# Last period of a graph attention layer: masking half of the score units in PSUM, and moving the denominators, contexts and output projection behind the loop

## The chip, the cores and the metric

The kernel runs on the 8 cores of one Trainium2 chip. Each core does one eighth of the target rows, with no communication between the cores. The time is the device time in microseconds (us) of the slowest core.

## What is computed

The layer is one block of masked attention and a feed-forward part over 4096 nodes of width 512, with 8 heads of 64. `x` are the sources, `h_target` the targets, and `adj` (4096 x 4096, about one entry in 128 set) says which source a target may see.

```
hs, ht = layer_norm(x), layer_norm(h_target)
q = (ht @ Wq + bq) / 8;  k = hs @ Wk + bk;  v = hs @ Wv + bv
logits = where(adj != 0, q . k per head, -1e30)
ctx = softmax(logits) . v
ht = layer_norm(ht + ctx @ Wo + bo)
out = layer_norm(x + ht + gelu(ht @ W1) @ W2)
```

All is float32. Most products are made of three matmuls on split numbers (high by high, low by high, high by low).

## The kernel before

Each core keeps its 512 targets in the free dimension. The 4096 sources are walked in 8 periods of 512. A period has 16 units: a unit is one pair of heads (`m`, 0 to 3) and one tile of 128 sources (`j`, 0 to 3), so 128 units in all, numbered by `u`. Units 112 to 127 are the last period; below they are called units 0 to 15 of it.

A unit is worked on by three engines in turn:

- TensorE, `scores(u)` (line 2268): six matmuls, two heads beside each other in the array, into the two banks of `s_ps`.
- ScalarE (line 1772, or 1776 in two halves): exp of the two banks into a slot of `prob`, a ring of four slots.
- VectorE, `mask(u)` (line 1945): the slot times the 0/1 bytes of `edge`; then `add_probs(u)` (line 1964): the slot is added to the running sums in `sums`, from which the softmax denominators come.
- TensorE, `products(u)` (line 2279): the masked slot times `v` into `acc_ps`, two units later.

There is one pair of score banks, so `scores(u + 1)` waits for the exp of unit `u`. In periods 0 to 6 TensorE projects the keys and values of the next period (lines 2216 and 2198, into the two banks of `w_ps`) between the scores of a unit and of the next. In the last period there is nothing left to project but one block of keys behind unit 0. In its place the end of the attention is spread over the loop, by hand: `after` in `fast_plan` puts `denominators(m)` (line 2293: 16 one-column matmul passes per head pair, which sum `sums` over the partitions) and `spread_inverse(m)` (line 2302: the reciprocals are spread over the partitions) between scores, and `attention_out(0, 0)` and `(0, 1)` (line 2321, the product with Wo) are behind units 12 and 14. For each head pair the chain is: denominators (D) on TensorE, a copy by ScalarE (line 1701), reciprocal on VectorE (line 1968), spread (B) on TensorE, a copy by ScalarE (line 1703), `context` on VectorE (line 1973), a high part by ScalarE (line 1709), a low part by VectorE (line 1978), then `attention_out`. Wo is split in the last period too, the high part by ScalarE (line 1716) and the low part by GpSimd (line 1599).

After the loop `attention_out` goes over the head pairs in the outer and the four target tiles `q` in the inner loop. `residual(q)` (line 2078) and a layer norm on VectorE follow for each tile, then a transpose (H, line 2155) on TensorE, and the feed-forward part, whose weights ScalarE (`split`, line 1800) and GpSimd (line 1602) split in turn. Each engine runs its instructions in the order written; they meet by semaphores.

```
def scores(u):
    ...
    if u > 0:
        pe.wait_ge(exp_ok, 2 * u)
```

```
for u in range(0, len(units), 2):
    scores(u)
    ...
    if u in after:
        (denominators if after[u][0] == "D" else spread_inverse)(after[u][1])
    scores(u + 1)
    ...
    for v in (u - 2, u - 1):
        if v >= 0:
            products(v)
```

Of the kernel before, what the change touches and what calls it, by code (L numbers as in the profile page):

```python
# [19 lines left out]
ALU = mybir.AluOpType  # L20
# [10 lines left out]
P = 128  # L31
# [1121 lines left out]
def fast_plan():  # L1153

    tasks, bank, fill, after = [], {}, {}, {}
# [35 lines left out]
    return tasks, bank, fill, after  # L1191
# [58 lines left out]
def fast(nc, io, scr, mem):  # L1250
# [5 lines left out]
    tasks, bank, fill, after = fast_plan()  # L1256
# [48 lines left out]
    def task_bank(task):  # L1305

        b = bank[task]
        return w_ps[:, b] if b < 2 else acc_ps[:, b - 2]
# [13 lines left out]
    ht_in, xt_in = ([sem(f"{n}{q}") for q in range(QT)] for n in ("ht_in", "xt_in"))  # L1322
    z_in = [sem(f"z_in{i}") for i in range(HEAD_X)]
    w_in = [[sem(f"w{n}{half}_in") for half in range(2)] for n in WEIGHTS]
    raw_in = [sem(f"raw_in{i}") for i in range(4)]
# [19 lines left out]
    edge_ok, scores_ok, exp_ok, prob_ok, pv_ok, added = (sem(n) for n in ("edge_ok", "scores_ok", "exp_ok", "prob_ok", "pv_ok", "added"))  # L1345
    top_row_ok, top_ok, top_turned, top_all, shift_ok = (sem(n) for n in ("top_row_ok", "top_ok", "top_turned", "top_all", "shift_ok"))
# [41 lines left out]
    def done_tasks(u):  # L1388

        at = u if u % 2 == 0 and u not in apart else u - 1 if u - 1 in apart else None  # L1390
        both, parts = fill.get(at, ((), ()))
        return (list(both) if 1 in parts else []) + ([after[u]] if u in after else [])
# [34 lines left out]
    def sync(sp):  # L1427
# [44 lines left out]
        sp.dma_start(ht[:, 0], ht_rows[0]).then_inc(ht_in[0], 16)  # L1472
        for i, name in enumerate(("ln1_scale", "ln1_bias")):
            sp.dma_start(mem["rows"][0:1, i], io[name].unsqueeze(0)).then_inc(ln1_in, 16)
        for q in range(1, QT):
            sp.dma_start(ht[:, q], ht_rows[q]).then_inc(ht_in[q], 16)
# [79 lines left out]
    def gpsimd(pool):  # L1556
# [60 lines left out]
    def scalar(act):  # L1617
# [66 lines left out]
        def take(task):  # L1684
# [15 lines left out]
            elif task[0] == "D":  # L1700
                act.copy(den[:, task[1]], result[:, 0:2 * QT].rearrange("p (q h) -> p q h", q=QT)).then_inc(act_took, 1)
# [3 lines left out]
        def context(m, q=None):

            cols = slice(0, T) if q is None else slice(q * P, (q + 1) * P)
            act.wait_ge(ctx_raw_ok, m + 1 + (q or 0))
            act.activation(ctx[0][:, m, cols], sums[:, m, 1, cols], ACT.Identity, bias=bv[:, m:m + 1]).then_inc(ctx_ok, 1)
# [51 lines left out]
        for u, (p, m, j) in enumerate(units):  # L1761
# [26 lines left out]
            if p == LAST and u % UNITS in (0, 4):  # L1788
                out_weights_hi(u % UNITS // 4)
            if p == LAST and u % UNITS in (10, 14):  # L1790
                context(u % UNITS // 4 - 2)

        act.activation(mem["warm"][:], nm[:, 0:1], ACT.Gelu_apprx_tanh)
        def split(f):
            act.wait_ge(raw_in[f // 4], 16)
# [5 lines left out]

        take(("B", PAIRS - 2))
        split(0)
        split(1)
        context(2)
        take(("D", PAIRS - 1))
        take(("B", PAIRS - 1))
        for q in range(QT):
            context(PAIRS - 1, q)
# [14 lines left out]
    def vector(dve):  # L1824
        def moments(n, q):

            i = QT * n + q + 1
            dve.wait_ge(*(ht_in[q], 16) if n == 0 else (h1_ok if n == 1 else y_ok, q + 1))
# [119 lines left out]
        def add_probs(u):  # L1948
# [4 lines left out]
            dve.wait_ge(prob_ok, u + 1)  # L1953
# [12 lines left out]
        def inverse_den(m):  # L1966
            dve.wait_ge(act_took, place["D", m] + 1)
            dve.reciprocal(rden[:, m], den[:, m]).then_inc(rden_ok, 1)

        def context(m, q=None):  # L1970
            cols = slice(0, T) if q is None else slice(q * P, (q + 1) * P)
            dve.wait_ge(act_took, place["B", m] + 1)
            dve.tensor_tensor(sums[:, m, 1, cols], acc_ps[:, m, cols], sums[:, m, 0, cols], ALU.mult).then_inc(ctx_raw_ok, 1)

        def context_lo(m, q=None):
            cols = slice(0, T) if q is None else slice(q * P, (q + 1) * P)
            dve.wait_ge(ctx_ok, m + 1 + (q or 0))
# [56 lines left out]
        for u, (p, m, j) in enumerate(units):  # L2034
# [5 lines left out]
            mask(u)  # L2040
            if u != len(units) - 2:
                if u == len(units) - 1:
                    add_probs(u - 1)
                add_probs(u)
# [19 lines left out]
            if p == LAST and at in (7, 11, 14):  # L2064
                inverse_den((at - 7) // 3)
            if p == LAST and at in (9, 13):
                context((at - 9) // 4)
            if p == LAST and at in (11, 15):
                context_lo((at - 11) // 4)
        context(2)  # L2070
        inverse_den(PAIRS - 1)
        context_lo(2)

# [7 lines left out]
        for q in range(QT):  # L2081
            context(PAIRS - 1, q)
        for q in range(QT):
            context_lo(PAIRS - 1, q)
# [58 lines left out]
    def tensor(pe):  # L2143
# [113 lines left out]
        def scores(u):  # L2257
# [5 lines left out]
            if u > 0:  # L2263
                pe.wait_ge(exp_ok, 2 * u)
            for i, (b, q) in enumerate(((0, q_hi), (1, q_hi), (0, q_lo))):
                for h in range(2):
                    rows = slice(h * HD, (h + 1) * HD)
                    last = pe.matmul(s_ps[:, h], kst[rows, m, b, j * P:(j + 1) * P], q[rows, m], start=(i == 0), stop=(i == 2))  # L2268
# [3 lines left out]
        def products(u):  # L2272

            p, m, j = units[u]
            pe.wait_ge(prob_ok, u + 1)
# [12 lines left out]
        def denominators(m):  # L2288
            pe.wait_ge(added, last_add(m))
            result = free_bank(("D", m))  # L2290
            for q in range(QT):
                for h in range(2):
                    last = pe.matmul(result[:, 2 * q + h:2 * q + h + 1], sums[:, m, h, q * P:(q + 1) * P], ones[:, 0:1], start=True, stop=True)  # L2293
            last.then_inc(filled, 1)

        def spread_inverse(m):

            pe.wait_ge(rden_ok, m + 1)
# [13 lines left out]
        def attention_out(m, q):  # L2312
            pe.wait_ge(ctx_lo_ok, m + 1 + (q if m == PAIRS - 1 else 0))
# [194 lines left out]
```

## Time and profile before

| | |
|---|---|
| median of 3 runs (lowest, highest) | 607.79 us (606.96, 609.17) |
| span of the profiled execution, slowest core | 607.4 us (cores 603.0 to 607.4) |
| TensorE matmuls busy | 563.0 us, 93% |
| VectorE busy | 471.6 us, 78% |
| ScalarE busy | 307.9 us, 51% |
| GpSimd busy | 76.2 us, 13% |

The profile is of one execution, on its slowest core. "Busy" is the sum of the instructions' durations on an engine; a TensorE that is busy need not run at its full clock. The granted clock (PEclk) is given as a share of the full 2.4 GHz; 0.50 is the lower level of 1.2 GHz. In a timeline each row is a start, a duration, the engine, the line, the operation, what it writes and reads, how many instructions are merged, and in brackets how long the engine sat idle before and who ended that.

### The profile page before, as it was taken

What the parts mean: (1) busy time and instruction counts of PE and PEld (TensorE: products, weight loads), DVE (VectorE), ACT (ScalarE), POOL (GpSimd) and SP (SyncE); (2) the same over time, 40 slices, a digit from 0 to 9 for tenths busy, and PEclk for the clock granted to TensorE, in tenths of its full rate; (3) what the DMA queues carried; (4) which work ended last, traced back from release to release, by engine and by line L of the source; (5) the groups of instructions that cost most, each with busy time, mean ns of one, the idle gap of its engine ahead of it and who ended that gap; (6) DMA issues with size and microseconds to landing.
All of it is one profiled execution on the core that took longest, in us unless ns stands there. A gap on an engine that the chain in (4) does not pass through costs nothing.

```text
span 607.4 us, 9348 instructions; the slowest of 8 cores (603.0 to 607.4 us)
## 1 busy us (share of the span) xinstructions
PE 563.0 (93%) x3559; PEld 373.8 (62%) x3559; DVE 471.6 (78%) x560; ACT 307.9 (51%) x393; POOL 76.2 (13%) x60
## 2 busy tenths in 40 slices
PE   3898899999999999999999999999889978999992
PEld 1666457666656656666666566665344657888871
DVE  5867787699999989989999998887878686344434
ACT  2575445656565655656655665555456523333420
POOL 2320000000001001000100100000110124344411
PEclk9999999999999999999999999999878898999997
DMA  7852254323313313131331111210620136000002
GB/s 235 251 141 70 20 153 57 107 56 68 90 35 90 41 55 116 3 89 53 71 88 34 39 4 36 61 44 2 195 83 0 21 113 214 1 0 1 1 1 73
DMA packets 35789, 42.67 MB, mean 70 GB/s; under 512 B 17347, under 2 KB 17347, under 8 KB 35738
## 3 DMA queue, kind: packets, MB, share of 16 engines
q1 hardware_dynamic: 35738, 42.01, 25.8%
q8 instruction: 30, 0.49, 0.3%
q14 instruction: 21, 0.17, 0.1%
HBM read 40.72 MB, written 1.11 MB: 69 GB/s over the span
## 4 chain that ended last, share of the span: by engine, by line
PE 84%; DVE 7%; ACT 4%; issue 3%; DMA 0%; ACTq 0%; POOLq 0%; SPq 0%; POOL 0%; DVEq 0%
PE f_w_ps L2216 26%; PE f_acc_ps L2279 17%; PE f_s_ps L2268 16%; PE f_acc_ps L2384 8%; PE f_acc_ps L2394 3%; PE f_w_ps L2198 3%; PE f_s_ps L2394 3%; ACT f_prob L1772 2%; PE f_w_ps L2189 1%; DVE f_prob L1945 1%; PE f_w_ps L2293 1%; PE f_acc_ps L2321 1%; PE f_acc_ps L2237 1%; DVE f_stats L1831 1%; ACT f_prob L1776 1%
## 5 line engine op out<-in xcount | busy, mean ns | idle before, releaser
L1772 ACT ACTIVATE f_prob<-f_s_ps,f_top,f_x_scale 128x1024 f32<-128x1024 f32 x114 | 137.6, 1207 | 121.4 <-PE f_s_ps L2268 100.7
L1945 DVE TENSOR_TENSOR f_prob<-f_prob,f_edge 128x1024 f32<-128x1024 f32 x128 | 157.6, 1231 | 42.0 <-ACT f_prob L1772 34.7
L2216 PE MATMUL f_w_ps<-f_wkv,f_zt 64*128 64x512 f32 x768 | 180.6, 389 | 0.0
L2216 PE MATMUL f_w_ps<-f_zt,f_wkv 64*128 64x512 f32 x720 | 174.8, 389 | 0.0
L1964 DVE TENSOR_TENSOR f_sums<-f_sums,f_prob 128x1024 f32<-128x1024 f32 x120 | 149.0, 1242 | 4.2
L2216 PEld LDWEIGHTS f_w_ps<-f_zt,f_wkv 64*128 64x128 f32 x720 | 132.3, 184 | 16.9 <-DVE f_kst L1922 0.3
L2216 PEld LDWEIGHTS f_w_ps<-f_wkv,f_zt 64*128 64x128 f32 x768 | 136.7, 184 | 8.7
L2268 PE MATMUL f_s_ps<-f_q,f_kst 64*128 64x512 f32 x768 | 119.7, 413 | 11.5 <-ACT f_prob L1772 6.9
L2279 PE MATMUL f_acc_ps<-f_prob,f_v 128*64 128x512 f32 x512 | 130.1, 631 | 0.0
L2268 PEld LDWEIGHTS f_s_ps<-f_q,f_kst 64*128 64x128 f32 x768 | 69.6, 186 | 74.0 <-ACT f_prob L1772 27.6
L2279 PEld LDWEIGHTS f_acc_ps<-f_prob,f_v 128*64 128x64 f32 x512 | 32.3, 141 | 62.3 <-issue 56.4
L2106 DVE TENSOR_TENSOR f_hg<-f_prob,f_hg 128x512 fp32r<-128x512 f32 x16 | 28.1, 1759 | 47.0 <-ACT f_hg L1820 47.0
L2384 PE MATMUL f_acc_ps<-f_hg,f_w 128*128 128x512 f32 (+1 forms) x216 | 48.3, 378 | 3.6 <-DVE f_hg L1918 3.6
L1579 POOL TENSOR_TENSOR f_x_rstd<-f_x_var,f_minus_half 128x4 f32<-128x4 f32 x8 | 13.8, 1724 | 295.2 <-DVE f_x_var L1872 295.2
L1602 POOL TENSOR_TENSOR f_w<-f_w_raw,f_w 128x1024 fp32r<-128x1024 f32 x16 | 38.3, 2399 | 82.1 <-ACT f_w L1800 82.1
L2384 PEld LDWEIGHTS f_acc_ps<-f_hg,f_w 128*128 128x128 f32 x216 | 39.1, 201 | 10.7 <-DVE f_hg L1918 4.2
L1800 ACT CAST f_w<-f_w_raw 128x1024 fp32r<-128x1024 f32 x16 | 16.7, 1049 | 42.8 <-PE f_s_ps L2394 41.6
L1693 ACT CAST f_kst<-f_w_ps 128x512 fp32r<-128x512 f32 x32 | 18.7, 584 | 34.7 <-PE f_w_ps L2189 34.7
L1776 ACT ACTIVATE f_prob<-f_s_ps,f_top,f_x_scale 128x512 f32<-128x512 f32 x28 | 20.3, 774 | 19.9 <-PE f_s_ps L2268 19.8
L1633 ACT ACTIVATE f_zt<-f_xt,f_cols 128x512 fp32r<-128x512 f32 x32 | 22.3, 715 | 8.8 <-PE f_w_ps L2189 8.8
L2394 PE MATMUL f_acc_ps<-f_w,f_hg 128*128 128x512 f32 x96 | 24.4, 391 | 0.5 <-DVE f_hg L2106 0.5
L1922 DVE TENSOR_TENSOR f_kst<-f_w_ps,f_kst 128x512 fp32r<-128x512 f32 x32 | 22.0, 686 | 3.4 <-ACT f_kst L1693 3.2
(133 smaller groups left out, 476.5 us busy)
## 6 DMA issues: line engine op xcount, KB each, us to landing
f_xt<-in_xt SPq DMA_DIRECT2D x32, 256.0 KB, 4.4
f_adj<-in_adj_t SPq DMA_DIRECT2D x16, 512.0 KB, 4.4
f_w_raw<-in_w SPq DMA_DIRECT2D x4, 2048.0 KB, 13.5
f_z<-in_x SPq DMA_DIRECT2D x28, 256.0 KB, 2.7
f_ht<-in_h_target SPq DMA_DIRECT2D x4, 256.0 KB, 4.1
f_sums<-in_Wq SPq DMA_DIRECT2D x2, 512.0 KB, 6.8
f_v<-in_x SPq DMA_DIRECT2D x1, 1024.0 KB, 10.3
f_sums<-in_Wk SPq DMA_DIRECT2D x2, 512.0 KB, 13.9
```

Source lines behind the costliest of these rows:

```text
L1602: pool.tensor_tensor(w12[:, f % WR, 1], raw(f), w12[:, f % WR, 0].bitcast(F32), ALU.subtract).then_inc(f_lo_ok, 1)
L1633: act.activation(zt[c % 2][0][:, k], xt[:, k], ACT.Copy, scale=scale_col[:, k:k + 1]).then_inc(x_hi_ok, 1)
L1772: act.activation(prob[:, u % PR], s_ps[:], ACT.Exp, bias=top[:, 3, m:m + 1], scale=scale).then_inc(exp_ok, 2)
L1776: act.activation(prob[:, u % PR, h], s_ps[:, h], ACT.Exp, bias=top[:, 3, m:m + 1], scale=scale).then_inc(exp_ok, 1)
L1945: dve.tensor_tensor(prob[:, u % PR], prob[:, u % PR], edge[:, p % 2, j].unsqueeze(1).broadcast_to([P, 2, T]), ALU.mult).then_inc(prob_ok, 1)
L1964: dve.tensor_tensor(sums[:, m], first, prob[:, u % PR], ALU.add).then_inc(added, 1)
L2106: dve.tensor_tensor(g_lo[:, f % GR], g32[:, f % 2], g_hi[:, f % GR].bitcast(F32), ALU.subtract).then_inc(g_lo_ok, 1)
L2216: last = pe.matmul(task_bank(task), x, y, start=((part, k, i) == (0, 0, 0)), stop=False)
L2268: last = pe.matmul(s_ps[:, h], kst[rows, m, b, j * P:(j + 1) * P], q[rows, m], start=(i == 0), stop=(i == 2))
L2279: last = pe.matmul(acc_ps[rows, m], v_sb[:, p % 2, j, m * P + h * HD:m * P + (h + 1) * HD], prob[:, u % PR, h], start=((p, j) == (0, 0)), ...
L2384: last = pe.matmul(up_bank(f)[:, targets], w12[:, f % WR, b, cols], h2t[a][:, k, targets], start=(k == 0 and i == 0), stop=(k == KT - 1 an ...
L2394: last = pe.matmul(attn_bank(q), g[:, f % GR, cols], w12[:, f % WR, b, D:], start=(f == 0 and i == 0), stop=(f == FT - 1 and i == 2))
```

## The change

- In the last period the odd units (`seeded`) are no longer masked after the exp. Before their scores are made, ScalarE writes into their banks 0 where there is an edge and -1e30 where there is none (`seed`), out of the bytes of `edge`. The scores are accumulated on top (their first matmul no longer starts a new sum), and the exp gives 0 where there is no edge. VectorE's `mask` falls away for these 8 units; `products` and `add_probs` wait for the exp instead.
- The odd units from 3 on have their scores in the two banks of `w_ps`, which are free by then; the even units and unit 1 stay in `s_ps`. A unit waits for the exp of the unit before it in the same banks.
- The seed of unit 1 follows the exp of unit 0 on ScalarE; the seed of each later odd unit follows the exp of the odd unit before it.
- The exp of the last period's units is one instruction over both banks, where it was two halves.
- `after` is gone: denominators, spreads, contexts, and `attention_out` are all behind the loop. The denominators of head pairs 0 to 2 are one task of 48 passes, in a bank of `s_ps`, ahead of the products of units 14 and 15; those of head pair 3 are a second one, between the spreads of pairs 1 and 2.
- `attention_out` does target tiles 0 and 1 over all head pairs first, then tiles 2 and 3. The last context is no longer cut in four.
- Wo's high part moves on ScalarE from the loop to behind it. Its low part moves from GpSimd to VectorE, behind the loop.
- The semaphores of the `h_target` and of the feed-forward weights' loads are shared (`ht_w12_in`).

The diff, cut to its core:

```diff
@@ fast_plan
-    for at in (6, 8, 10, 12, 14):
-        u = UNITS * (NC - 1) + at
-        after[u] = ("D", (at - 6) // 4) if at % 4 == 2 else ("B", (at - 8) // 4)
-        put(after[u], 1)
-    for task in (("B", PAIRS - 2), ("D", PAIRS - 1), ("B", PAIRS - 1)):
-        put(task, 1)
+    for task, b in ((("D", 0), 6), (("B", 0), 0), (("B", 1), 1), (("D", 1), 6), (("B", 2), 0), (("B", 3), 1)):
+        put(task, b)
@@ fast
+    def seeded(u):
+        return u > UNITS * LAST and u % 2 == 1
+    def score_banks(u):
+        return w_ps if seeded(u) and u > UNITS * LAST + 1 else s_ps
+    def wait_prob(eng, u):
+        if seeded(u):
+            eng.wait_ge(exp_ok, 2 * u + 2)
+        else:
+            eng.wait_ge(prob_ok, mask_at[u])
@@ gpsimd
-        for half, parts in enumerate(W_HALF):
-            pool.wait_ge(w_hi_ok, 2 * len(WEIGHTS) + half + 1)
-            pool.tensor_tensor(wo[1][:, parts], wo_raw[:, parts], wo[0][:, parts].bitcast(F32), ALU.subtract).then_inc(w_lo_ok["pool"], 1)
@@ scalar
+        def seed(u):
+            p, m, j = units[u]
+            before = banks_before(u)
+            act.wait_ge(edge_ok, 2 * p + j // 2 + 1)
+            if before is None:
+                wait_taken(act, ("K", LAST, PAIRS - 1))
+                wait_taken(act, ("V", LAST, PAIRS - 1))
+            else:
+                act.wait_ge(exp_ok, 2 * before + 2)
+            act.activation(score_banks(u)[:], edge[:, p % 2, j].unsqueeze(1).broadcast_to([P, 2, T]), ACT.Copy,
+                           bias=NEG, scale=-NEG).then_inc(seed_ok, 1)
...
-            if u in fill or u - 1 in fill or p < LAST:
-                act.wait_ge(scores_ok, 2 * u + 2)
-                act.activation(prob[:, u % PR], s_ps[:], ACT.Exp, bias=top[:, 3, m:m + 1], scale=scale).then_inc(exp_ok, 2)
-            else:
-                for h in range(2):
-                    act.wait_ge(scores_ok, 2 * u + h + 1)
-                    act.activation(prob[:, u % PR, h], s_ps[:, h], ACT.Exp, bias=top[:, 3, m:m + 1], scale=scale).then_inc(exp_ok, 1)
+            act.wait_ge(scores_ok, 2 * u + 2)
+            act.activation(prob[:, u % PR], score_banks(u)[:], ACT.Exp, bias=top[:, 3, m:m + 1], scale=scale).then_inc(exp_ok, 2)
+            if u == UNITS * LAST:
+                seed(u + 1)
+            elif seeded(u) and u + 2 < len(units):
+                seed(u + 2)
...
-        take(("B", PAIRS - 2))
+        out_weights_hi(0)
+        out_weights_hi(1)
+        take(("D", 0))
         split(0)
+        take(("B", 0))
+        take(("B", 1))
+        context(0)
+        take(("D", 1))
+        context(1)
+        take(("B", 2))
+        take(("B", 3))
+        context(2)
+        context(3)
         split(1)
@@ vector
-            mask(u)
...
+            if not seeded(u):
+                mask(u)
+            add_probs(u)
...
+        out_weights_lo(0)
+        inverse_den(("D", 0))
+        out_weights_lo(1)
+        context(0)
+        context(1)
+        context_lo(0)
+        inverse_den(("D", 1))
+        context_lo(1)
         context(2)
-        inverse_den(PAIRS - 1)
+        context(3)
         context_lo(2)
+        context_lo(3)
@@ tensor
-            if u > 0:
-                pe.wait_ge(exp_ok, 2 * u)
+            if seeded(u):
+                pe.wait_ge(seed_ok, seed_at[u])
+            elif u > 0:
+                pe.wait_ge(exp_ok, 2 * banks_before(u) + 2)
...
+                    last = pe.matmul(score_banks(u)[:, h], kst[rows, m, b, j * P:(j + 1) * P], q[rows, m],
+                                     start=(i == 0 and not seeded(u)), stop=(i == 2), skip_group_check=seeded(u))
...
-            if u in after:
-                (denominators if after[u][0] == "D" else spread_inverse)(after[u][1])
...
-            if u == len(units) - 4:
-                attention_out(0, 0)
-            if u == len(units) - 2:
-                attention_out(0, 1)
-        spread_inverse(PAIRS - 2)
+        denominators(("D", 0))
         products(len(units) - 2)
         products(len(units) - 1)
-        attention_out(0, 2)
-        attention_out(0, 3)
-        denominators(PAIRS - 1)
-        for q in range(QT):
-            attention_out(1, q)
-        spread_inverse(PAIRS - 1)
-        for m in (2, 3):
-            for q in range(QT):
+        spread_inverse(0)
+        spread_inverse(1)
+        denominators(("D", 1))
+        spread_inverse(2)
+        spread_inverse(3)
+        for m in range(PAIRS - 1):
+            for q in range(2):
+                attention_out(m, q)
+        for q in range(2):
+            attention_out(PAIRS - 1, q)
+        for q in range(2, QT):
+            for m in range(PAIRS):
                 attention_out(m, q)
```

## Rows read from the trace of the kernel before

**Rows 1.** The page's busy time, share of the span and instructions of each engine.

```profile
PE 563.0 (93%) x3559; PEld 373.8 (62%) x3559; DVE 471.6 (78%) x560; ACT 307.9 (51%) x393; POOL 76.2 (13%) x60
```

**Rows 2.** Busy time by stretches (columns as named in the first line).

```profile
core 7: us, PE busy (x) PEld busy (x) DVE busy (x) ACT busy (x) POOL busy (x), PEclk, DMA share, GB/s
...
360.00:420.00 60.00, 60.00 (x426) 37.95 (x426) 50.10 (x45) 33.36 (x35) 0.00 (x0) 1.00 0.12 36
420.00:450.00 30.00, 26.61 (x137) 13.07 (x133) 25.73 (x21) 15.13 (x20) 4.89 (x2) 0.86 0.44 141
450.00:480.00 30.00, 28.84 (x165) 14.12 (x165) 24.16 (x25) 17.18 (x26) 0.00 (x0) 0.85 0.00 1
```

**Rows 3.** The chain that ended last, 420 to 515 us: start, duration, engine and line.

```profile
422.30 0.68 PE f_s_ps L2268 x6
...
456.46 1.87 PE f_acc_ps L2279 x8
...
459.24 1.88 PE f_w_ps L2293 x16
461.11 0.89 PE f_s_ps L2268 x6
462.01 3.26 PE f_acc_ps L2279 x8
...
479.80 1.02 PE f_w_ps L2302 x16
...
491.30 1.36 PE f_s_ps L2321 x6
```

**Rows 4.** Timeline of the last period: mask, add, and a wait of ScalarE.

```profile
458.13 1.22 DVE L1945 TENSOR_TENSOR f_prob<-f_prob,f_edge 128x1024 f32<-128x1024 f32 x1
...
459.39 1.22 DVE L1964 TENSOR_TENSOR f_sums<-f_sums,f_prob 128x1024 f32<-128x1024 f32 x1
...
466.52 1.45 ACT L1776 ACTIVATE f_prob<-f_s_ps,f_top,f_x_scale 128x512 f32<-128x512 f32 x2 [2.95 <-PE f_s_ps L2268]
```

**Rows 5.** Busy time in stretches of 2 us, columns as in rows 2.

```profile
460.00:462.00 2.00, 2.00 (x18) 1.58 (x20) 2.00 (x3) 1.62 (x4) 0.00 (x0) 1.00 0.00 0
462.00:464.00 2.00, 2.00 (x8) 0.62 (x8) 1.90 (x3) 1.45 (x2) 0.00 (x0) 0.58 0.00 0
464.00:466.00 2.00, 2.00 (x8) 0.69 (x6) 1.97 (x2) 0.00 (x0) 0.00 (x0) 0.56 0.00 0
466.00:468.00 2.00, 1.43 (x20) 0.85 (x16) 0.89 (x3) 1.48 (x3) 0.00 (x0) 1.00 0.00 0
```

**Rows 6.** ScalarE's groups by line and shape: busy us, mean ns, idle before.

```profile
L1772 ACT ACTIVATE f_prob<-f_s_ps,f_top,f_x_scale 128x1024 f32<-128x1024 f32 x114 | 137.6, 1207 | 121.4 <-PE f_s_ps L2268 100.7 <-DVE f_top L1938 20.7
...
L1730 ACT ACTIVATE f_edge<-f_adj 128x1024 uint8<-128x1024 f32 x16 | 16.7, 1046 | 0.1
```

**Rows 7.** Timeline of the start of the last period.

```profile
428.65 1.19 PE L2268 MATMUL f_s_ps<-f_q,f_kst 64*128 64x512 f32 x6
...
429.66 1.05 ACT L1716 CAST f_zt<-f_xt 128x1024 fp32r<-128x1024 f32 x1
...
429.77 1.94 PE L2279 MATMUL f_acc_ps<-f_prob,f_v 128*64 128x512 f32 x8
...
430.79 2.37 POOL L1599 TENSOR_TENSOR f_zt<-f_xt,f_zt 128x1024 fp32r<-128x1024 f32 x1 [88.16 <-ACT f_zt L1716]
...
431.92 2.32 DVE L1945 TENSOR_TENSOR f_prob<-f_prob,f_edge 128x1024 f32<-128x1024 f32 x1 [1.43 <-ACT f_prob L1772]
...
432.96 1.45 ACT L1776 ACTIVATE f_prob<-f_s_ps,f_top,f_x_scale 128x512 f32<-128x512 f32 x2 [1.15 <-PE f_s_ps L2268]
```

**Rows 8.** Timeline of the end of the last period and of the attention.

```profile
475.54 1.45 ACT L1776 ACTIVATE f_prob<-f_s_ps,f_top,f_x_scale 128x512 f32<-128x512 f32 x2 [0.18 <-PE f_s_ps L2268]
...
480.87 0.59 ACT L1703 COPY f_sums<-f_w_ps 128x512 f32<-128x512 f32 x1 [2.37 <-PE f_w_ps L2302]
...
493.37 0.69 DVE L2078 TENSOR_TENSOR f_ht<-f_acc_ps,f_ht 128x512 f32<-128x512 f32 x1 [1.00 <-PE f_acc_ps L2321]
...
498.97 1.58 PE L2155 MATMUL f_w_ps<-f_ident,f_ht 128*128 128x128 f32 x8 [3.59 <-DVE f_ht L1848]
```

More of the change, by code:

```diff
@@ L1153, in fast_plan @@
 def fast_plan():
-    tasks, bank, fill, after = [], {}, {}, {}
+    tasks, bank, fill = [], {}, {}
     def put(task, b):
@@ L1255, in fast @@
     LOWER, UPPER = slice(0, HD), slice(HD, P)
-    tasks, bank, fill, after = fast_plan()
+    tasks, bank, fill = fast_plan()
     place = {task: i for i, task in enumerate(tasks)}
@@ L1321, in fast @@
         "mask_in", "ln1_in", "cols_in", "late_in", "adj_in", "whole_x_in"))
-    ht_in, xt_in = ([sem(f"{n}{q}") for q in range(QT)] for n in ("ht_in", "xt_in"))
+    ht_w12_in, xt_in = ([sem(f"{n}{q}") for q in range(QT)] for n in ("ht_w12_in", "xt_in"))
     z_in = [sem(f"z_in{i}") for i in range(HEAD_X)]
     w_in = [[sem(f"w{n}{half}_in") for half in range(2)] for n in WEIGHTS]
-    raw_in = [sem(f"raw_in{i}") for i in range(4)]
     rank_dma = sem("rank_dma")
@@ L1368, in fast, with banks_before, pair_of @@
             add_at[u] = add_at[u + 1]
+    def seeded(u):
+        return u > UNITS * LAST and u % 2 == 1
+    def score_banks(u):
+        return w_ps if seeded(u) and u > UNITS * LAST + 1 else s_ps
+    def banks_before(u):
+        return next((v for v in range(u - 1, -1, -1) if score_banks(v) is score_banks(u)), None)
+    mask_at, seed_at, masks, seeds = {}, {}, 0, 0
+    for u in range(UNITS * NC):
+        masks += not seeded(u)
+        seeds += seeded(u)
+        mask_at[u], seed_at[u] = masks, seeds
+    def wait_prob(eng, u):
[3 more added lines that the diff above has]
+            eng.wait_ge(prob_ok, mask_at[u])
+    def pair_of(task):
+        return slice(0, PAIRS - 1) if task[1] == 0 else slice(PAIRS - 1, PAIRS)
     def last_add(m):
@@ L1391, in done_tasks @@
         both, parts = fill.get(at, ((), ()))
-        return (list(both) if 1 in parts else []) + ([after[u]] if u in after else [])
+        return list(both) if 1 in parts else []
     def x_tiles(u):
@@ L1700, in take, with context @@
             elif task[0] == "D":
[L1701 removed]
+                to = den[:, pair_of(task)].rearrange("p m q h -> p (m q h)")
+                act.copy(to, result[:, 0:to.shape[1]]).then_inc(act_took, 1)
             else:
                 act.copy(sums[:, task[1], 0], result).then_inc(act_took, 1)
[L1705 to L1709, printed above, removed]
+        def seed(u):
[9 more added lines that the diff above has]
+                           bias=NEG, scale=-NEG).then_inc(seed_ok, 1)
+        def context(m):
+            act.wait_ge(ctx_raw_ok, m + 1)
+            act.activation(ctx[0][:, m], sums[:, m, 1], ACT.Identity, bias=bv[:, m:m + 1]).then_inc(ctx_ok, 1)
         def out_weights_hi(half):
@@ L2286, in turn_tops, with denominators @@
             pe.transpose(tops_ps, top[:, 1, m:m + 1].broadcast_to([P, P]), ident[:]).then_inc(top_turned, 1)
[L2288 to L2293, printed above, removed]
+        def denominators(task):
+            result = free_bank(task)
+            if task[1] == 0:
+                pe.wait_ge(exp_ok, 2 * (len(units) - 1))
+            pairs = range(PAIRS)[pair_of(task)]
+            for i, m in enumerate(pairs):
+                pe.wait_ge(added, last_add(m))
+                for q in range(QT):
+                    for h in range(2):
+                        at = 2 * QT * i + 2 * q + h
+                        last = pe.matmul(result[:, at:at + 1], sums[:, m, h, q * P:(q + 1) * P], ones[:, 0:1], start=True, stop=True)
             last.then_inc(filled, 1)
         def spread_inverse(m):
-            pe.wait_ge(rden_ok, m + 1)
+            pe.wait_ge(rden_ok, 1 if m < PAIRS - 1 else 2)
+            if m < 2:
+                pe.wait_ge(exp_ok, 2 * len(units))
             result = free_bank(("B", m))
@@ L2318, in attention_out @@
             if (m, q) == (0, 2):
-                pe.wait_ge(exp_ok, 2 * len(units))
+                wait_taken(pe, ("D", 1))
             for i, (a, b) in enumerate(((0, 0), (0, 1), (1, 0))):
```

74 lines of the change are left out of this document (27 added, 47 removed).

## Prediction

> **What bounds the kernel now.** I read the page first: TensorE's matmuls are busy for 93% of the span, VectorE for 78%, ScalarE for 51% [rows 1]. Such shares are averages, so next came the busy time by stretches. In the full periods TensorE is busy without a gap at granted clock 1.00; in the last period, roughly 425 to 478 us, the clock is 0.85 or 0.86 and no engine is full [rows 2]. That is where the change works, so I read this stretch in the chain of waits, then in the timeline.
>
> The chain [rows 3] is TensorE almost throughout: scores, products, denominators, scores, products. Behind that is a hand-over. There is one pair of score banks, so TensorE's next scores wait for ScalarE's exp, and ScalarE waits for TensorE, which has products and denominators ahead of the next scores: 2.95 us before one exp [rows 4]. From unit 2's exp at 432.96 [rows 7] to the end of unit 15's (475.54 + 1.45 = 476.99) [rows 8] lie 44 us for 14 units, 6.3 us for a pair of units.
>
> The clock makes it worse. The products of two units take 1.87 us in one place and 3.26 us in another [rows 3]. The slow ones follow 1.88 us of denominators and 0.89 us of scores, and the granted clock is 1.00 up to 462 us and 0.58 and 0.56 behind [rows 3, 5]: the lower level, 1.2 GHz, for part of the time. TensorE had not been idle before it fell; it had been issuing one-column matmuls. I count the denominators as work that lets the clock fall.
>
> **The loop after the change.** The eight even units keep their mask, the eight odd ones lose it. For a pair (even e, odd o) the engines do:
> - VectorE: mask(e), add(e), add(o): 3 x 1.22 us [rows 4], 3.7 us with issue. It was four such instructions and more.
> - ScalarE: two exps of 1.21 us [rows 6] and one seed. ScalarE writing bytes into PSUM does not occur before. The nearest row is the instruction over the same 128x1024 elements that makes the bytes, 1.05 us [rows 6]; the far end is 1.45 us, what two half exps take [rows 4]. Below 1.05 us nothing is gained, as VectorE then bounds. I take 1.05: 3.5 us, 3.6 with hand-overs. The upper end adds 0.4 us to ScalarE, thus 0.3 us to a pair and 2 us over six.
> - TensorE: scores 0.89, scores 0.68 where nothing waits [rows 3], products 1.94 [rows 7]: 3.5 to 3.6 us at full clock. Accumulating on a seeded bank costs no more than on a fresh one: two of three matmuls in a group accumulate already.
>
> The three are nearly even, so I use 3.7 us for a pair. The cycle of waits fits into it: seed (1.05), the odd scores (0.89), their exp (1.21), with the even exp partly beside the odd scores, is 3.3 to 3.6 us. TensorE then has hardly a gap, and I expect the clock to stay at 1.00 in the loop.
>
> The start: unit 1's exp no longer stands behind the split of Wo (1.05 us from 429.66) but follows its scores, which end at 429.84. The scores of unit 2 follow the products that end at 431.71 [rows 7], so unit 2's exp starts at about 431.7 + 0.9 + 0.05 = 432.65. Six pairs later, 432.65 + 22.2 = 454.85, starts unit 14's exp; with unit 15's, 2.45 us more, the loop ends for ScalarE at 457.3. Before: 476.99. **Loop: -19.7 us.** GpSimd's part of Wo goes too, beside which a mask took 2.32 us [rows 7]; that is in the difference already.
>
> **The tail after the change.** What left the loop now lies bare on TensorE. Counted from the end of unit 15's exp, first at full clock throughout: the products of units 12 and 13 end at +0.4 (their turn comes after unit 15's scores, which wait for the last seed, 2.4 us before the origin); denominators of three pairs, 3 x 1.88 = 5.64, to +6.0; products of units 14 and 15, 1.87, to +7.9; two spreads, 2 x 1.02, to +9.95; the last denominators to +11.8; two spreads to +13.9; then seven groups of three matmuls at 1.36 / 2 = 0.68 until target tile 0 is whole: +4.8, to +18.65 [rows 3]. Before, the residual began 493.37 - 476.99 = 16.4 us behind the last exp [rows 8]. **Tail: +2.25 us.**
>
> The rest of the moved work hides here. ScalarE's split of Wo (two of 1.05 us) and VectorE's low parts, now two of 1.22 us in place of GpSimd's, lie under the 5.64 us of denominators and the products behind them. If that cover were gone they would cost up to 4.5 us. The copies (0.59 us [rows 8]), reciprocals, contexts and their splits are a chain over ScalarE and VectorE that needs about 17 us from the origin, 1 us less than TensorE needs to come to the third head pair. ScalarE's split of the first feed-forward weights waits for all products and stands ahead of the first spread's copy; that spread takes as long (1.02 us), so it costs nothing, and GpSimd's half (2.37 us for this shape [rows 7]) is done before the low parts of the contexts come. No DMA is added. SP's queue keeps its order: the load of the targets' own x goes with the products' end, the second half of the feed-forward weights waits for all four target tiles and so loses some 3 us of its lead, with eight blocks of work before its first use.
>
> The new order of target tiles helps. Before, TensorE sat idle (3.59 us) while VectorE took the residual and the norm of tiles 0 and 1; the transpose came 498.97 - 493.37 = 5.6 us behind the residual's start [rows 8]. Now tile 1's last group and tiles 2 and 3, nine groups or 6.1 us, run in that time. **+0.5 us**, as TensorE ends just behind VectorE. From there on all is as before. Sum at full clock: -19.7 + 2.25 + 0.5 = -17.0 us.
>
> **What the clock takes back.** Of the four blocks of denominators before (1.88 us each), three were followed by the lower clock; the rows show one of them [rows 3, 5]. Now three stand in a row, 5.64 us, and a fourth follows 4 us later. All 64 passes, 7.5 us, could go at half speed, or none. I take the third of the three blocks at half (+1.9), the products behind it at 3.26 (+1.4), and half of the last block (+1.0): **+4.3 us**. The bounds: nothing, and everything from the first denominators to tile 0 at half: 5.6 + 1.4 + 4.1 + 1.9 + 4.8 = 17.8 us.
>
> That rows 5 decide this is a choice. The Trainium skill (TensorE: Matmul & The Clock Gate, "Why this matters for your kernels") names idle gaps of TensorE between bursts as what brings the clock down; by that advice alone the denominators, which leave no gap, would cost no clock, and the sum would be -17.0. Rows 3 and 5 speak against it here, in a stretch where TensorE did not idle.
>
> The sum is made against the profiled span, 607.4 us. The median of the runs is 607.79, 0.4 above it. Forecast: 607.4 - 17.0 + 4.3 + 0.4 = 595.1, said as **595 us**.
>
> **The rivals.**
> 1. The forecast: the loop goes at 3.7 us a pair, and the clock falls behind the denominators. Its own range, with the seed's upper end and the clock's share from 2 to 8 us, is 592 to 600. Chance 0.58.
> 2. The denominators hold the clock: -17.0, **591 us**. For it: one-column matmuls still keep TensorE's queue full, and other causes could be found for each fall before. Against it: rows 5. Chance 0.20. (The advice cited above comes out here.)
> 3. The clock stays low for most of the tail: two of the three blocks (+3.8), the products (+1.4), the last block (+1.9), two spreads (+2.0), three groups of the output (+2.0), 11.1 in all: **602 us**. For it: spreads are short matmuls with waits between, so work that lets the clock rise is rare before the output. Chance 0.10.
> 4. Slower than before: the lower clock holds from the denominators through the whole of the attention's output, +17.8 and another 6.1 for the nine groups behind tile 0: -17.0 + 23.9 = +6.9, **615 us**. It decides once the low stretch costs more than 17.0 us, that is, practically all between the first denominators and tile 0. Against it: after each fall before, the clock was back behind a few microseconds of products and scores (1.00 again from 466 us on) [rows 5]. Chance 0.06.
>
> The remaining 0.06 is no change: the loop shortens, but the seeds serialise ScalarE and TensorE so that a pair costs near 6 us, as now. Against it: the cycle worked out above.
>
> **How the numbers follow.** About 0.3%, 1.8 us, is what a measurement of this kernel can tell from no change. Cases 1 to 3 are all faster by more: 0.88. The remainder is the same: 0.06. Case 4 is slower: 0.06. The range 589.5 to 602 holds case 1, case 2 with 1 us below it, and half of case 3: a little over 0.8.
>
> **What would show it.** In the profile after: VectorE has 120 masks; 8 new ScalarE instructions over 128x1024 write PSUM, near 1.05 us each; in the loop, exps of one parity start 3.7 us apart, ScalarE's waits for scores are short, and PEclk is 1.00 up to the denominators. Unit 15's exp ends about 20 us earlier. Three denominator blocks stand in a row with PEclk at 1.00 in their first part and 0.50 within or behind; the transposes follow the last output matmul without a gap. The prediction is wrong if the pairs take over 4.5 us, if the seeds take over 1.5 us, or if PEclk stays at 1.00 (case 2) or near 0.50 (cases 3, 4) throughout the tail.

## The result, and the profile after

The changed kernel takes 594.89 us (median of 5 runs, 594.43 to 595.65), the kernel before 608.83 us beside it (606.96 to 609.42): a ratio of 0.977 (95% interval 0.9753 to 0.9788). The profiled execution took 595.3 us, with a span of 593.2 us on its slowest core, core 6. Where a time below is given as single runs, the other runs of that kernel were disturbed and are left out.

The page's busy times after, to be laid beside [rows 1]:

```profile
PE 557.0 (94%) x3559; PEld 375.0 (63%) x3559; DVE 458.6 (77%) x546; ACT 311.4 (52%) x382; POOL 71.4 (12%) x58
```

TensorE has the same 3559 matmuls. VectorE has lost 13.0 us and 14 instructions, the eight masks among them. None of these sums shows where 14 us of span went; the stretches do. Busy time by stretches after (start and end, length, busy time of TensorE's matmuls and weight loads, VectorE, ScalarE and GpSimd, granted clock, DMA share, GB/s), the first two for [rows 2], the others for [rows 5]:

```profile
420.00:450.00 30.00, 29.69 (x169) 13.76 (x165) 25.84 (x23) 23.70 (x24) 0.00 (x0) 1.00 0.45 141
450.00:480.00 30.00, 29.86 (x197) 22.05 (x196) 18.14 (x21) 16.53 (x22) 4.75 (x2) 0.83 0.11 36
458.00:460.00 2.00, 2.00 (x17) 2.00 (x17) 1.90 (x3) 1.87 (x2) 0.00 (x0) 0.84 0.00 0
460.00:462.00 2.00, 2.00 (x11) 2.00 (x11) 0.71 (x1) 0.00 (x0) 0.00 (x0) 0.50 0.00 0
468.00:470.00 2.00, 2.00 (x26) 2.00 (x24) 0.00 (x0) 1.27 (x2) 0.75 (x1) 0.60 0.11 8
470.00:472.00 2.00, 2.00 (x25) 1.83 (x22) 1.41 (x3) 1.58 (x3) 1.61 (x1) 1.00 0.90 262
```

In the loop (to about 456 us) the clock is 1.00 and TensorE has no gap to speak of. Behind it TensorE is busy without a gap too, and the clock falls to 0.50 in the middle of the denominators, between 458 and 460 us, and comes back between 468 and 470 us. The chain of waits after (start, duration, engine and line), for [rows 3]:

```profile
440.56 1.21 ACT f_prob L1806
441.85 1.04 ACT f_w_ps L1738
442.93 0.97 PE f_w_ps L2307 x6
443.90 1.87 PE f_acc_ps L2319 x8
445.76 0.89 PE f_s_ps L2307 x6
446.66 0.77 PE f_w_ps L2307 x6
...
447.92 1.20 ACT f_prob L1806
...
456.63 7.79 PE f_s_ps L2338 x48
464.42 3.61 PE f_acc_ps L2319 x8
468.03 2.58 PE f_w_ps L2349 x32
470.61 1.88 PE f_s_ps L2338 x16
472.49 1.90 PE f_w_ps L2349 x32
474.38 5.01 PE f_acc_ps L2368 x21
```

The chain repeats after two pairs: from the odd exp at 440.56 over its successor's seed, scores, products, even scores and odd scores to the odd exp at 447.92, 7.36 us, thus 3.68 us a pair. It runs over the seed in one pair and over TensorE alone in the next; the two are nearly even. The timeline after, for [rows 4] and [rows 8]:

```profile
437.14 1.22 DVE L1981 TENSOR_TENSOR f_prob<-f_prob,f_edge 128x1024 f32<-128x1024 f32 x1
437.99 1.03 ACT L1738 ACTIVATE f_w_ps<-f_edge 128x1024 f32<-128x1024 uint8 x1
438.40 2.56 DVE L2000 TENSOR_TENSOR f_sums<-f_sums,f_prob 128x1024 f32<-128x1024 f32 x2
439.46 1.21 ACT L1806 ACTIVATE f_prob<-f_s_ps,f_top,f_x_scale 128x1024 f32<-128x1024 f32 x1 [0.44 <-PE f_s_ps L2307]
...
440.87 1.22 DVE L1981 TENSOR_TENSOR f_prob<-f_prob,f_edge 128x1024 f32<-128x1024 f32 x1
...
455.28 1.20 ACT L1806 ACTIVATE f_prob<-f_w_ps,f_top,f_x_scale 128x1024 f32<-128x1024 f32 x1
...
479.41 0.69 DVE L2119 TENSOR_TENSOR f_ht<-f_acc_ps,f_ht 128x512 f32<-128x512 f32 x1 [2.12 <-PE f_acc_ps L2368]
...
485.34 1.03 PE L2192 MATMUL f_w_ps<-f_ident,f_ht 128*128 128x128 f32 x8
```

One mask and two adds fill VectorE's pair (the masks start 3.73 us apart), a seed takes 1.03 us, and where ScalarE waited 2.95 us it now waits 0.44. Unit 15's exp ends at 456.48 instead of 476.99. The transposes no longer have an idle TensorE in front of them.

### The profile page after: what moved, and what is told of

The parts are those of the page before. It is cut to its first block, busy times and chain, and to the rows that moved or that the text cites. A ratio compares the mean times of both kernels' runs of the same rounds, so it can differ in the third digit from the quotient of the medians.

```text
span 593.2 us, 9337 instructions; the slowest of 8 cores (590.8 to 593.2 us)
## 1 busy us (share of the span) xinstructions
PE 557.0 (94%) x3559; PEld 375.0 (63%) x3559; DVE 458.6 (77%) x546; ACT 311.4 (52%) x382; POOL 71.4 (12%) x58
## 4 chain that ended last, share of the span: by engine, by line
PE 85%; DVE 6%; ACT 4%; issue 3%; DMA 0%; ACTq 0%; POOLq 0%; POOL 0%; SPq 0%; DVEq 0%
PE f_w_ps L2253 28%; PE f_acc_ps L2319 17%; PE f_s_ps L2307 15%; PE f_acc_ps L2429 8%; PE f_acc_ps L2439 3%; PE f_w_ps L2235 3%; PE f_s_ps L2439 3%; ACT f_prob L1806 2%; PE f_s_ps L2338 2%; PE f_w_ps L2226 1%; PE f_w_ps L2307 1%; PE f_acc_ps L2274 1%; DVE f_stats L1867 1%; ACT f_v L1721 1%; PE f_acc_ps L2368 1%
## 5 line engine op out<-in xcount | busy, mean ns | idle before, releaser
L1806 ACT ACTIVATE f_prob<-f_s_ps,f_top,f_x_scale 128x1024 f32<-128x1024 f32 x121 | 146.2, 1208 | 123.4 <-PE f_s_ps L2307 103.4
L1981 DVE TENSOR_TENSOR f_prob<-f_prob,f_edge 128x1024 f32<-128x1024 f32 x120 | 146.7, 1223 | 36.1 <-ACT f_prob L1806 35.4
L2000 DVE TENSOR_TENSOR f_sums<-f_sums,f_prob 128x1024 f32<-128x1024 f32 x120 | 147.0, 1225 | 5.3 <-ACT f_prob L1806 0.7
L2319 PE MATMUL f_acc_ps<-f_prob,f_v 128*64 128x512 f32 x512 | 125.7, 612 | 0.0
L2307 PE MATMUL f_s_ps<-f_q,f_kst 64*128 64x512 f32 x726 | 111.4, 408 | 6.8 <-ACT f_prob L1806 6.8
L2307 PEld LDWEIGHTS f_s_ps<-f_q,f_kst 64*128 64x128 f32 x726 | 65.6, 184 | 66.1 <-ACT f_prob L1806 29.8
L2439 PE MATMUL f_s_ps<-f_w,f_hg 128*128 128x512 f32 x96 | 24.1, 389 | 0.0
```

The costliest lines, as they stand in the source:

```text
L1806: act.activation(prob[:, u % PR], score_banks(u)[:], ACT.Exp, bias=top[:, 3, m:m + 1], scale=scale).then_inc(exp_ok, 2)
L1981: dve.tensor_tensor(prob[:, u % PR], prob[:, u % PR], edge[:, p % 2, j].unsqueeze(1).broadcast_to([P, 2, T]), ALU.mult).then_inc(prob_ok, 1)
L2000: dve.tensor_tensor(sums[:, m], first, prob[:, u % PR], ALU.add).then_inc(added, 1)
L2307: last = pe.matmul(score_banks(u)[:, h], kst[rows, m, b, j * P:(j + 1) * P], q[rows, m], start=(i == 0 and not seeded(u)), stop=(i == 2), ...
L2319: last = pe.matmul(acc_ps[rows, m], v_sb[:, p % 2, j, m * P + h * HD:m * P + (h + 1) * HD], prob[:, u % PR, h], start=((p, j) == (0, 0)), ...
L2439: last = pe.matmul(attn_bank(q), g[:, f % GR, cols], w12[:, f % WR, b, D:], start=(f == 0 and i == 0), stop=(f == FT - 1 and i == 2))
```

## The experiments

Seven kernels undo or alter one part of the changed kernel, one carries an edit over to the kernel before. None leaves out any part of the computation. Three (the move alone, masks with both pairs of banks, seeds with one pair) separate the parts of the loop; one doubles the seed's cost; one puts Wo back; one undoes the order of the target tiles; two test the clock.

**The move alone.** No seeds, no second pair of score banks, VectorE masks every unit; the denominators, contexts and Wo stay behind the loop, and the new order of the target tiles and the exp in one piece stay as well.

```diff
-        return w_ps if seeded(u) and u > UNITS * LAST + 1 else s_ps
+        return s_ps
...
-            if not seeded(u):
-                mask(u)
+            mask(u)
...
-                                     start=(i == 0 and not seeded(u)), stop=(i == 2), skip_group_check=seeded(u))
+                                     start=(i == 0), stop=(i == 2))
```

> The kernel after without seeds and without the second pair of score banks: all units masked by VectorE, all scores in the one pair; denominators, contexts and output stay behind the loop. Theory (a pair of units is a chain of hand-overs): scores 0.95, exp 1.26, scores 0.95, products 1.87 beside the second exp, 5.0 to 5.2 us a pair in place of 3.7, over seven pairs 9 to 11 us more than after: 605 us (603 to 608), so nearly no gain against before by the move alone. Rival 1 (VectorE's four instructions bound, the second pair of banks is worth nothing): the same as with masks and two pairs of banks, 601 to 603.5. Rival 2 (the move out of the loop is the gain): under 599.

Measured: 605.49 us (single runs 605.4 to 605.87) against 608.83, ratio 0.9945 (0.9924 to 0.9966). A pair takes 5.13 us. TensorE and ScalarE in its timeline, core 1:

```profile
443.36 0.97 PE L2300 MATMUL f_s_ps<-f_q,f_kst 64*128 64x512 f32 x6 [1.41 <-ACT f_prob L1803]
...
444.47 1.20 ACT L1803 ACTIVATE f_prob<-f_s_ps,f_top,f_x_scale 128x1024 f32<-128x1024 f32 x1 [1.17 <-PE f_s_ps L2300]
...
449.60 1.20 ACT L1803 ACTIVATE f_prob<-f_s_ps,f_top,f_x_scale 128x1024 f32<-128x1024 f32 x1 [1.17 <-PE f_s_ps L2300]
```

Each exp waits for its scores, and the odd unit's scores wait 1.41 us for the exp before: the hand-over of [rows 4] is still there, only shorter. The loop is 9.9 us shorter than before (42.35 us on core 1, for 52.20), the tail to tile 0's residual 6.9 us longer (23.31 for 16.38), as its 48 denominator passes take 7.79 us and the products behind them 3.61 here too. The move is worth 3 us together with the new order of the target tiles and the exp in one piece. As that order alone is worth some 5 us in the changed kernel (below), the move without it may gain nothing; no run shows it.

**Masks, with both pairs of banks.** The second pair is kept, but VectorE masks the odd units too.

```diff
-            if not seeded(u):
-                mask(u)
+            mask(u)
...
-            if seeded(u):
-                pe.wait_ge(seed_ok, seed_at[u])
-            elif u > 0:
+            if u > 0 and banks_before(u) is not None:
```

> The kernel after without seeds: VectorE masks the odd units again, which keep their second pair of score banks; all else stays. Theory (VectorE's four instructions would bound): a pair of units takes 4 x 1.23 = 4.9 to 5.0 us in place of 3.7, over seven pairs 8 to 9.5 us more: 603.5 us (602 to 605). Rival 1 (the second pair of banks alone gave the gain, and ScalarE without seeds is freer): 593 to 596. Rival 2 (the gaps of TensorE let the clock fall in the loop as well): over 605, with PEclk under 0.9 in the loop.

Measured: 602.97 us (601.04 to 603.24), ratio 0.989 (0.9867 to 0.9914). VectorE and one wait of TensorE in its timeline, core 5:

```profile
443.53 1.22 DVE L1974 TENSOR_TENSOR f_prob<-f_prob,f_edge 128x1024 f32<-128x1024 f32 x1
...
444.78 1.23 DVE L1993 TENSOR_TENSOR f_sums<-f_sums,f_prob 128x1024 f32<-128x1024 f32 x1
...
445.92 1.22 DVE L1974 TENSOR_TENSOR f_prob<-f_prob,f_edge 128x1024 f32<-128x1024 f32 x1
...
447.20 1.08 PE L2312 MATMUL f_acc_ps<-f_prob,f_v 128*64 128x512 f32 x4 [1.12 <-DVE f_prob L1974]
```

VectorE is full, with two masks and two adds to a pair of 4.79 us, and TensorE's products wait for its mask. With the second pair of banks, VectorE is the bound; the seed is what relieves it.

**Seeds, with one pair of banks.** The odd units are seeded as in the changed kernel, but all scores go into `s_ps`, so a seed follows the exp of the even unit just before.

```diff
-        return w_ps if seeded(u) and u > UNITS * LAST + 1 else s_ps
+        return s_ps
...
-            if u == UNITS * LAST:
+            if u + 1 < len(units) and seeded(u + 1):
                 seed(u + 1)
-            elif seeded(u) and u + 2 < len(units):
-                seed(u + 2)
```

> The kernel after with its seeds, but all scores in the one pair of banks, so that a seed follows the exp of the unit just before it. Theory (the second pair of banks is what lets the seed pay): the seed, 1.03 us, comes into the chain of hand-overs: scores 0.95, exp 1.26, seed 1.08, scores 0.95, products 1.87, 6.0 to 6.2 us a pair in place of 3.7, over seven pairs 15 to 18 us more than after: 611 us (608 to 614), slower than before. Rival (the mask taken from VectorE pays by itself): 600 or less.

Measured: 631.71 us (single runs 631.18 to 632.5), ratio 1.0375 (1.035 to 1.04). Slower, as expected, but by 23 us instead of 2; the size was wrong. The timeline of core 4, then its stretches:

```profile
441.37 1.20 ACT L1806 ACTIVATE f_prob<-f_s_ps,f_top,f_x_scale 128x1024 f32<-128x1024 f32 x1 [3.82 <-PE f_s_ps L2305]
442.67 1.03 ACT L1738 ACTIVATE f_s_ps<-f_edge 128x1024 f32<-128x1024 uint8 x1
...
443.75 1.21 PE L2305 MATMUL f_s_ps<-f_q,f_kst 64*128 64x512 f32 x6 [2.53 <-ACT f_s_ps L1738]
...
444.88 3.32 PE L2317 MATMUL f_acc_ps<-f_prob,f_v 128*64 128x512 f32 x8
...
449.24 1.20 ACT L1806 ACTIVATE f_prob<-f_s_ps,f_top,f_x_scale 128x1024 f32<-128x1024 f32 x1 [2.94 <-PE f_s_ps L2305]
```

```profile
440.00:456.00 16.00, 10.95 (x40) 3.90 (x40) 7.35 (x6) 6.87 (x6) 0.00 (x0) 0.71 0.16 56
488.00:504.00 16.00, 16.00 (x64) 11.66 (x62) 3.83 (x4) 4.30 (x6) 0.00 (x0) 0.50 0.00 1
```

TensorE waits 2.53 us for exp and seed, and in this loop the clock is 0.71, so that the products take 3.32 us and a pair 7.87 us here (from 441.37 to 449.24) and 9.20 the next time, instead of some 6. In the tail it is at 0.50 over 16 us. The expectation left the clock out. What sets it off in this loop is not isolated: what the rows show beside the move alone is the longer wait, 2.53 us for 1.41 there, where TensorE is busy 11.78 of 16 us at clock 1.00.

**The seed twice.** Each seed is written two times, the second after the first is done.

```diff
+            for again in range(2):
+                if again:
+                    act.wait_ge(seed_ok, 2 * seed_at[u] - 1)
...
-                pe.wait_ge(seed_ok, seed_at[u])
+                pe.wait_ge(seed_ok, 2 * seed_at[u])
```

> The kernel after with each seed written twice, the second time over the first. Theory (the three engines are nearly even in the loop, so ScalarE is at its bound): 1.0 to 1.1 us more for each of the seven later pairs, the first seed is hidden behind a projection: 6 to 8 us more than after, 601.5 us (600.5 to 603). Rival (VectorE bounds the loop and ScalarE has slack): 0 to 2 us more.

Measured: single runs of 601.93 and 602.11 us, 7.1 more than the changed kernel; with two runs there is no interval. ScalarE and one wait of TensorE in its timeline, core 3:

```profile
444.62 2.09 ACT L1741 ACTIVATE f_w_ps<-f_edge 128x1024 f32<-128x1024 uint8 x2
...
446.76 0.97 PE L2310 MATMUL f_w_ps<-f_q,f_kst 64*128 64x512 f32 x6 [0.83 <-ACT f_w_ps L1741]
```

The pair takes 4.55 us, 0.87 more than 3.68; that is most of the second seed's 1.04. So ScalarE stood within 0.2 us of being the bound at one seed a pair. VectorE had nothing left: its three instructions follow each other without a gap, at 3.73 us a pair by its masks at 437.14 and 440.87, a little more than the 3.68 us of the exps.

**Wo back in the loop.** ScalarE splits its high part at units 0 and 4, GpSimd makes the low part, as before.

```diff
+            if p == LAST and u % UNITS in (0, 4):
+                out_weights_hi(u % UNITS // 4)
...
-                pe.wait_ge(w_lo_ok["dve"], len(WEIGHTS) + 2)
+                pe.wait_ge(w_lo_ok["pool"], len(WEIGHTS) + 2)
```

> The kernel after with the split of Wo put back into the loop, its high part on ScalarE behind units 0 and 4 and its low part on GpSimd. Theory (behind the loop it lies under the denominators, in the loop it does not): unit 1's exp starts 0.8 us later, ScalarE loses 1.05 us in the pair of unit 4, and two instructions of VectorE wait up to 2.4 us for GpSimd: 1 to 3 us more than after, 597 us (595.5 to 598). Rival (it was no part of the gain): no change, 594.3 to 595.5.

Measured: 596.45 us (single runs 596.16 to 596.46), 1.6 more, with every one of these runs above those of the changed kernel (594.43 to 595.65). GpSimd and VectorE in its timeline, core 3:

```profile
438.36 2.60 POOL L1624 TENSOR_TENSOR f_zt<-f_xt,f_zt 128x1024 fp32r<-128x1024 f32 x1 [5.71 <-ACT f_zt L1754]
438.77 4.60 DVE L2003 TENSOR_TENSOR f_sums<-f_sums,f_prob 128x1024 f32<-128x1024 f32 x2
```

Two adds take 4.60 us beside GpSimd's subtraction where they take 2.56 alone. The Trainium skill (SBUF — State Buffer, "Who interferes with whom") says that a VectorE instruction with two inputs in SBUF contends with a GpSimd instruction that reads SBUF; these rows agree. Behind the loop the same work costs nothing that can be seen: TensorE is busy 29.86 of 30.00 us from 450 to 480 us there, and the chain after runs over TensorE alone from 456.63 to 479.39, as the prediction had it.

**The old order of the output.** All four target tiles for a head pair before the next pair.

```diff
-        for m in range(PAIRS - 1):
-            for q in range(2):
-                attention_out(m, q)
...
+        for m in range(PAIRS):
+            for q in range(QT):
+                attention_out(m, q)
```

> The kernel after, with the output product in the old order: head pairs outside, target tiles inside. Theory: tile 0 is whole behind 13 groups of three matmuls and not 7, 6 x 0.68 = 4.1 us later, and TensorE then idles about 3.6 us for the norm of tiles 0 and 1: 3.5 to 4 us more, 598.6 us (598 to 599.5). Rival (VectorE's chain of contexts, not TensorE, sets when the residual begins): 0 to 1.5 us more.

Measured: single runs of 599.89, 600.39 and 602.19 us, ratio 0.9867 (0.9838 to 0.9896). Timeline of core 7:

```profile
483.73 0.69 DVE L2119 TENSOR_TENSOR f_ht<-f_acc_ps,f_ht 128x512 f32<-128x512 f32 x1 [6.20 <-PE f_acc_ps L2368]
...
489.32 0.99 PE L2192 MATMUL f_w_ps<-f_ident,f_ht 128*128 128x128 f32 x5 [3.60 <-DVE f_ht L1884]
```

The residual starts 4.3 us later, and the old idle time of TensorE before the transposes is back at 3.60 us (3.59 in [rows 8]). From the transposes to the end this kernel takes 1.1 us more (108.98 for 107.86), and the clock is 0.73 over 486 to 496 us, where core 6 of the changed kernel has 0.83; the expectation did not count that. The new order is worth 5 us or more.

**Dense denominators, in the changed kernel.** The 64 passes stay, each with 128 moving columns of ones instead of one; the result's column that is read is the same.

```diff
-                        last = pe.matmul(result[:, at:at + 1], sums[:, m, h, q * P:(q + 1) * P], ones[:, 0:1], start=True, stop=True)
+                        last = pe.matmul(result[:, at:at + P], sums[:, m, h, q * P:(q + 1) * P], ones[:, 0:1].broadcast_to([P, P]), start=True, stop=True)
```

> The kernel after, but each pass of the denominators multiplies by 128 equal columns of ones and not by one; a later pass writes over the columns that are not wanted, so the result is the same. Theory (one-column passes let the clock fall): the granted clock stays at 1.00 from 456 to 472 us, the block of 48 passes takes about 5.7 us in place of 7.8, the products behind it 1.94 in place of 3.68, the next two spreads 2.1 in place of 2.6: 4.0 to 4.5 us less, 590.5 us (589.5 to 591.5). Rival 1 (the clock falls for another cause, such as the waits at the end of the loop): the fall stays, no change, 594 to 596. Rival 2 (a pass takes longer with 128 columns): the block takes over 7 us at full clock, 594 to 598.

Measured: 591.66 us (590.67 to 592.74), ratio to the kernel before 0.9712 (0.9693 to 0.9731): 3.2 us less than the changed kernel, the fastest of all, and 0.2 above the range expected. The timeline of core 1, then its stretch:

```profile
457.68 5.62 PE L2338 MATMUL f_s_ps<-f_ones,f_sums 128*128 128x128 f32 x48
...
463.24 1.94 PE L2319 MATMUL f_acc_ps<-f_prob,f_v 128*64 128x512 f32 x8
...
465.00 1.92 PE L2349 MATMUL f_w_ps<-f_ident,f_den 128*64 128x128 f32 x32
```

```profile
456.00:472.00 16.00, 16.00 (x150) 12.67 (x149) 11.54 (x14) 10.52 (x16) 2.35 (x1) 1.00 0.21 67
```

The block takes 5.62 us instead of 7.79, the products behind it 1.94 instead of 3.61, the spreads 1.92 instead of 2.58, and the clock is 1.00 throughout this stretch on all eight cores. A pass with 128 columns costs no more than one with one column did at full clock (5.64 us for 48 by [rows 3]); TensorE's weight loads are busy 2.00 of 2.00 us between 458 and 460 us with either, which may be what sets its length.

**Dense denominators, in the kernel before.** The same edit there (`2 * q + h : 2 * q + h + P`).

> The kernel before, with the same edit to its four blocks of denominators. Theory (one-column passes let the clock fall): the falls of the clock behind the blocks near 448, 462 and 476 us go, those behind the waits near 435 and 442 us stay; each fall had stretched two units' products by 1.4 us and scores by up to 0.6, so 3 to 5 us less on the slowest core: 604.5 us (603 to 606) against 608.8. Rival (falls come from the hand-over's waits alone): no change, 608 to 609.5.

Measured: 607.49 us (single runs 605.95 to 609.61) against 609.07, ratio 0.9975 (0.9961 to 0.9989). Stretches of core 2, then two waits of TensorE there:

```profile
446.00:450.00 4.00, 2.62 (x14) 0.77 (x10) 3.97 (x4) 2.69 (x4) 0.00 (x0) 1.00 0.01 4
450.00:454.00 4.00, 2.45 (x24) 1.58 (x26) 3.78 (x5) 0.77 (x2) 0.00 (x0) 0.87 0.00 0
454.00:458.00 4.00, 4.00 (x15) 1.27 (x16) 2.37 (x3) 1.45 (x2) 0.00 (x0) 0.70 0.00 0
...
462.00:466.00 4.00, 2.45 (x26) 1.33 (x22) 3.56 (x6) 1.81 (x3) 0.00 (x0) 1.00 0.00 0
```

```profile
451.55 1.09 PE L2302 MATMUL f_w_ps<-f_ident,f_den 128*64 128x128 f32 x16 [2.94 <-DVE f_den L1968]
...
465.11 1.09 PE L2302 MATMUL f_w_ps<-f_ident,f_den 128*64 128x128 f32 x16 [1.55 <-DVE f_den L1968]
```

The falls behind the denominators are gone. Before, the products behind the three blocks in the loop took 2.8 to 3.5 us in 18 of 24 cases, on seven of the eight cores (1.94 at full clock); here they take 1.94 in all 24. (462 to 466 us was 0.57 before on core 7, and is 1.00 here.) But the gain is 1.6 us where 4.3 was expected. Two things ate it. TensorE now waits where it was slow (2.45 busy of 4.00 us): its spread waits for VectorE's reciprocal, 1.55 us before 465.11, and that stands in VectorE's order behind a mask and an add of 1.22 us each. Core 4 before, where no block was followed by a fall, has the same wait, 1.56 us. And the clock falls elsewhere: on cores 1, 2 and 5 behind the wait of 2.94 us, here between 450 and 458 us, on the other cores behind the waits of 1.6 us near 434 or 440 us, as before. So the denominators were one cause of the low clock before, not the only one.

## Where the prediction was right and where it was not

Terms in us, each from the profiled execution of its kernel, core 7 before and core 6 after:

| step | predicted | measured |
|---|---|---|
| loop, unit 0's scores to the end of unit 15's exp | -19.7 | 52.20 to 32.35: -19.85 |
| tail to tile 0's residual, with the clock | +2.25 + 4.3 | 16.38 to 22.93: +6.55 |
| residual to transposes | +0.5 | 5.60 to 5.93: +0.33 |
| transposes to the end | 0 | 108.43 to 107.86: -0.57 |
| start of the last period on the profiled core | 0 | 424.79 to 424.13: -0.66 |
| span | 607.4 to 594.7 | 607.4 to 593.2 |

Unit 0's scores, from which the loop is counted, in the timelines before and after:

```profile
424.79 0.97 PE L2268 MATMUL f_s_ps<-f_q,f_kst 64*128 64x512 f32 x6
424.13 0.96 PE L2307 MATMUL f_s_ps<-f_q,f_kst 64*128 64x512 f32 x6
```

- **The loop** was right in mechanism and size: 3.68 us a pair (3.7 forecast), a seed of 1.03 us (1.05), VectorE's three instructions without a gap, clock 1.00. The experiments show that this is one effect of two parts: the second pair of banks without the seed leaves VectorE as the bound (602.97), the seed without the second pair serialises and lowers the clock (631.71), and what is left without either is worth 3 us.
- **Where the hidden work lies** was right: Wo costs nothing behind the loop and 1.6 us within it.
- **The clock's cause** was right, and shown: with 128 columns in place of one, and nothing else changed, the fall goes, on all eight cores in the tail and behind all 24 blocks in the loop before. The prediction took the loop's falls from core 7, where each of the three blocks has one; on core 4 none has. To keep TensorE's clock, the Trainium skill (TensorE: Matmul & The Clock Gate, "Why this matters for your kernels") advises against idle gaps between bursts of matmuls. Here the clock fell without such a gap, to 0.50 in stretches where TensorE was busy 2.00 of 2.00 us. The second case, 591 us, is what came once the columns were dense: 591.66.
- **The clock's price was right in sum and wrong in its places.** The step "the third of the three blocks at half (+1.9), the products behind it at 3.26 (+1.4), and half of the last block (+1.0)" failed in its last term. The clock fell in the middle of the 48 passes and not at their last third: they lost 7.79 - 5.64 = 2.15, the products 3.61 - 1.87 = 1.74, the first two spreads, forecast at full clock, 2.58 - 2.04 = 0.54; the last block lost nothing, 1.88 us at clock 1.00. Together 4.4, near 4.3 because the misses cancel. The cores differ besides: the 48 passes took 5.58 us on the best, where the clock fell only behind them, and 8.39 on the worst.
- **The output's order** was right where the sum has it: the groups ahead of tile 0 took 5.01 us (4.8 forecast), and the transposes came 0.33 us later behind the residual (0.5). The prediction gave the order no price of its own; taken back, it costs 5.5 us by the middle run, as tile 0 comes later and the clock behind the gap is lower. Of the 0.57 us from the transposes to the end nearly all lies in the eight transposes themselves, 1.58 us in [rows 8] and 1.03 after.
- **The step from span to time**, "+0.4", was wrong: it compared a span with a median. Wherever both are known, 2.0 to 2.2 us lie around the span of the profiled execution (595.3 for 593.2). The span came out 1.5 lower than forecast, and the two errors cancel: that 595.1 is so near 594.89 is luck in this step.

Left open: why one block of 16 passes is mostly followed by the lower clock in the loop before [rows 3] but not in the tail after; what sets the clock off in the loop with seeds and one pair of banks; and what besides the denominators lowers it in the loop before. Those falls stand behind waits of TensorE of 1.6 to 2.9 us, but waits of 1.62 us also pass without a fall, as on core 2 with the dense passes. No run separates these.

## What to carry to other kernels

When three engines share a loop evenly, a second buffer and a lighter engine pay only together: counted from the move alone, the second pair of banks gave 3 us, the seed by itself cost 26, and both gave 11 here. A TensorE that is busy without a gap can still lose its clock, as it did here; look at the granted clock in and behind narrow matmuls, and where a pass costs the same with more columns, give it more. Order the end of a stage so that the first part of the next one's input is whole early, and let the other parts run under it.

## What the runs showed of the hardware

- 48 matmuls with one moving column took 7.79 us, the same with 128 columns 5.62 us: the wider ones are the faster, as the granted clock stays at 1.00 instead of falling to 0.50.
- In the loop with waits of 2.53 us before the odd scores the clock was 0.71 over 16 us, in that of the move alone, with waits of 1.41 us, 1.00.
- ScalarE turns 128x1024 bytes into float32 in PSUM in 1.03 us, as fast as it makes such bytes in SBUF (1.05 in [rows 6]), and TensorE accumulates six matmuls of scores on top in 0.97 us (442.93 in the chain after), as long as on a fresh bank (443.36 in the move alone).
